# Attention's units and its last steps in another order, on eight cores

**Profile.** The page is one execution under the profiler, slowest core; times in us unless marked ns, Lnnn a source line. Parts: engine busy times, 40 slices in busy tenths (PEclk is TensorE's granted clock), DMA queues, the critical chain, the costliest instruction groups (busy, mean ns, idle before and its releaser), DMA issues.

```text
span 141.7 us, 3178 instructions; the slowest of 8 cores (133.0 to 141.7 us)
## 1 busy us (share of the span) xinstructions
PE 134.4 (95%) x1079; PEld 126.6 (89%) x1079; DVE 100.0 (71%) x272; ACT 115.5 (81%) x248; POOL 100.0 (71%) x81
## 2 busy tenths in 40 slices
PE   7897899998999999999999999999999999999991
PEld 5575687775999999999999999999999999999990
DVE  0499999986388965866565787677656766866682
ACT  4469999956799979998989799989888989897650
POOL 4447799973199997697868687978776888777200
PEclk9999999999999888888888888888888888888899
DMA  5549940442036777463997554646564646000001
GB/s 93 145 104 273 225 163 0 123 124 93 0 108 137 209 207 193 141 199 43 228 304 216 160 176 148 196 135 190 141 208 127 196 140 199 0 0 0 0 5 37
DMA packets 8792, 19.08 MB, mean 135 GB/s; under 512 B 1216, under 2 KB 3016, under 8 KB 8776
## 3 DMA queue, kind: packets, MB, share of 16 engines
q1 hardware_dynamic: 8776, 18.87, 47.3%
HBM read 18.73 MB, written 0.14 MB: 133 GB/s over the span
## 4 chain that ended last, share of the span: by engine, by line
PE 84%; DVE 8%; DMA 3%; POOL 1%; issue 1%; SPq 1%; ACT 0%; ACTq 0%
PE bank L900 16%; PE bank L903 16%; PE bank L901 16%; PE bank L920 8%; PE bank L927 8%; PE bank L921 8%; PE bank L788 4%; PE bank L808 3%; DMA ctx_sb<-in_ctxT 3%; PE bank L776 2%; DVE qkpack L471 2%; DVE bank L524 2%; POOL qhead L201 1%; DVE rspread L562 1%; PE bank L833 1%
## 5 line engine op out<-in xcount | busy, mean ns | idle before, releaser
L296 POOL TENSOR_TENSOR wlo<-wraw,whi 128x768 fp32r<-128x768 f32 (+1 forms) x44 | 80.7, 1834 | 21.8 <-ACT whi L432 21.1
L672 DVE SCALAR_TENSOR_TENSOR bank<-bank,wbias,gact 128x256 f32<-128x256 f32 x84 | 37.3, 488 | 30.4 <-ACT gact L410 30.1
L900 PE MATMUL bank<-xhi,whi 128*128 128x256 f32 x172 | 52.1, 303 | 0.0
L903 PE MATMUL bank<-xlo,whi 128*128 128x256 f32 x172 | 52.1, 303 | 0.0
L901 PE MATMUL bank<-xhi,wlo 128*128 128x256 f32 x172 | 52.0, 302 | 0.0
L410 ACT ACTIVATE gact<-bank,wbias 128x256 f32<-128x256 f32 x88 | 37.3, 479 | 12.4 <-PE bank L903 12.4
L900 PEld LDWEIGHTS bank<-xhi,whi 128*128 128x128 f32 x172 | 37.3, 217 | 0.1
L903 PEld LDWEIGHTS bank<-xlo,whi 128*128 128x128 f32 x172 | 37.4, 217 | 0.0
L901 PEld LDWEIGHTS bank<-xhi,wlo 128*128 128x128 f32 x172 | 37.3, 217 | 0.0
L432 ACT ACTIVATE whi<-wraw 128x768 fp32r<-128x768 f32 (+1 forms) x41 | 34.9, 851 | 0.0
L689 DVE TENSOR_TENSOR hlo<-bank,hhi 128x512 fp32r<-128x512 f32 x40 | 27.3, 683 | 0.2
(11 more groups left out here) (120 smaller groups left out, 131.4 us busy)
## 6 DMA issues: line engine op xcount, KB each, us to landing
wraw<-in_wpair SPq DMA_DIRECT2D x40, 384.0 KB, 3.4
wraw<-in_wlast SPq DMA_DIRECT2D x4, 320.0 KB, 2.8
mixb<-shares SPq DMA_DIRECT2D x1, 512.0 KB, 5.8
mask_sb<-in_mask SPq DMA_DIRECT2D x2, 128.0 KB, 3.5
x<-in_x SPq DMA_DIRECT2D x1, 128.0 KB, 2.7
w<-in_wts SPq DMA_DIRECT2D x1, 128.0 KB, 3.3
ctx_sb<-in_ctxT SPq DMA_DIRECT2D x1, 128.0 KB, 4.0
w<-in_wts SPq DMA_DIRECT2D x2, 64.0 KB, 3.4
```

Of the source, the lines that this page charges most:

```text
L296: pool.tensor_tensor(lo[:, 0:w], raw[:, 0:w], hi[:, 0:w].bitcast(F32), ALU.subtract).then_inc(s_w, 1)
L672: ins = dve.scalar_tensor_tensor(out=dst, in0=src, scalar=bias, in1=gate, op0=ALU.add, op1=ALU.mult)
L900: pe.matmul(dst, hi, xhi[:, :], start=True, stop=False)
L903: return pe.matmul(dst, hi, xlo[:, :], start=False, stop=True)
```

**Old kernel.**

- median of 3 runs: 143.66 us (143.15 to 144.16)
- the profiled execution: 143.56 us, span of its slowest core 141.7 us
- spans of the cores: 140.8 to 141.7 us (cores 0 to 3), 133.0 to 133.4 us (cores 4 to 7)
- mean granted TensorE clock: 0.872 to 0.879 (cores 0 to 3), 0.976 to 0.979 (cores 4 to 7)
- PE, PEld busy: 134.4 us (95%), 126.6 us (89%)
- ACT, DVE, POOL busy: 115.5 us (81%), 100.0 us (71%), 100.0 us (71%)
- chain that ended last: PE 84%, DVE 8%, DMA 3%

**Task.**

```python
x = x + attention(layernorm(x), ctx, ctx, mask)       # 16 heads, DK = 8
#   scores = q k^T / sqrt(DK), -inf where mask == 0; softmax over the keys; p v; times wo^T, + bo
x = x + ffn(layernorm(x))                             # E = 4 experts, 128 -> 2730 -> 128
#   logits = x router_w; the two largest, softmaxed, are the shares of the experts
#   expert e: (silu(x gate_w[e] + gate_b[e]) * (x up_w[e] + up_b[e])) down_w[e] + down_b[e]
```

**Change tried.** In the unit loop the four scores are issued first, and then the eight transpositions of unit u-2. The last units' sums are inverted as eight columns into a new buffer and then copied, repeated, to the one that is transposed; this stands ahead of both divisions on VectorE. The copy of the last unit's first half goes from VectorE to ScalarE. On TensorE the second small transposition of the values stands between the last unit's two halves, both output transpositions stand ahead of the last unit's values, and of the two products that add up to the second output tile the order is turned.

```diff
--- before.py
+++ after.py
@@ -86,7 +86,7 @@
         qkpack = sb("qkpack", [P, G, 2, S], F32R)
         qhead = sb("qhead", [P, G, HG, S], F32R)
         vaug = sb("vaug", [P, QT, HEADS, VW])
-        probsum = sb("probsum", [P, DIRECT, HG])
+        probsum, rsum = sb("probsum", [P, DIRECT, HG]), sb("rsum", [P, DIRECT, HG])
         rspread = sb("rspread", [P, HG, DIRECT, VW // DIRECT])
         negtop = [sb(f"negtop{r}", [P, HG]) for r in range(4)]
         prob = [sb(f"prob{r}", [P, HG, S]) for r in range(2)]
@@ -161,7 +161,8 @@
         s_sc, s_top, s_exp, s_pt = sem("scores_done"), sem("top_made"), sem("probs_made"), sem("probs_transposed")
         s_pt0, s_pt1, s_pv = sem("half0_copied"), sem("half1_copied"), sem("values_weighted")
         s_ov, s_ovt, s_rden, s_onat = sem("ov_copied"), sem("ov_transposed"), sem("rden_made"), sem("onat_made")
-        s_spread_r, s_inv, s_od = sem("inverses_spread"), sem("inverses_copied"), sem("last_units_divided")
+        s_rsum, s_spread_r, s_inv, s_od = (sem("last_sums_inverted"), sem("inverses_spread"), sem("inverses_copied"),
+                                           sem("last_units_divided"))
         s_ot, s_oT0, s_oT1 = sem("o_transposed"), sem("oT_copied_first"), sem("oT_copied_second")
         s_wo, s_x1 = sem("wo_done"), sem("x1_made")
         s_stat2, s_var2, s_rstd2, s_xn2 = sem("stats2_made"), sem("variance2_made"), sem("rstd2_made"), sem("xn2_made")
@@ -388,6 +389,8 @@
                     half0(u - 1)
                 if u >= 1:
                     half1(u - 1)
+            act.wait_ge(s_pt0, UNITS - 1)
+            half0(UNITS - 1)
             half1(UNITS - 1)
             act.wait_ge(s_ot, 1)
             act.activation(oT[:, 0:P], oT_bank[0][:, 0:P], ACT.Copy).then_inc(s_oT0, 1)
@@ -559,8 +562,10 @@
 
             def invert_sums():
                 dve.wait_ge(s_exp, 2 * UNITS)
-                dve.reciprocal(rspread[:, :, :, :], probsum[:, :, :].rearrange("p d j -> p j d").unsqueeze(3)
-                               .to_broadcast([P, HG, DIRECT, VW // DIRECT])).then_inc(s_rspread, 1)
+                dve.reciprocal(rsum[:, :, :], probsum[:, :, :]).then_inc(s_rsum, 1)
+                dve.wait_ge(s_rsum, 1)
+                dve.tensor_copy(rspread[:, :, :, :], rsum[:, :, :].rearrange("p d j -> p j d").unsqueeze(3)
+                                .to_broadcast([P, HG, DIRECT, VW // DIRECT])).then_inc(s_rspread, 1)
 
             def add_residual(t):
                 dve.wait_ge(s_wo, t + 1)
@@ -588,10 +593,9 @@
             copy_ov(0)
             half0(UNITS - 2)
             copy_ov(1)
-            divide(0)
             invert_sums()
-            half0(UNITS - 1)
-            divide(1)
+            for qt in range(QT):
+                divide(qt)
             divide_direct()
             for t in range(QT):
                 add_residual(t)
@@ -831,11 +835,11 @@
                 if qt == 0:
                     pe.wait_ge(s_exp, 2 * UNITS - 1)
                 return pe.matmul(wo_bank[qt][:, 0:P], oT[:, qt * P:(qt + 1) * P], w4[:, 3, :],
-                                 start=qt == 0, stop=True)
+                                 start=True, stop=qt == 0)
 
             def project_direct():
                 pe.wait_ge(s_od, 1)
-                return pe.matmul(wo_bank[1][:, 0:P], odiv[:, :], wo_sb[:, :], start=True, stop=False)
+                return pe.matmul(wo_bank[1][:, 0:P], odiv[:, :], wo_sb[:, :], start=False, stop=True)
 
             def transpose_xn2(qt):
                 pe.wait_ge(s_xn2, qt + 1)
@@ -848,8 +852,8 @@
             for u in range(UNITS):
                 for half in range(2):
                     score(u, half)
-                    if u >= 2:
-                        transpose_probs(u - 2, half)
+                for half in range(2 if u >= 2 else 0):
+                    transpose_probs(u - 2, half)
                 if u == 0:
                     project_values()
                     pe.wait_ge(s_pack, packed(1, 1))
@@ -863,18 +867,18 @@
                 transpose_probs(UNITS - 2, half)
             weigh_values(UNITS - 3)
             transpose_ov(0)
-            for half in range(2):
-                transpose_probs(UNITS - 1, half)
+            transpose_probs(UNITS - 1, 0)
             transpose_ov(1)
-            transpose_o(0)
+            transpose_probs(UNITS - 1, 1)
             weigh_values(UNITS - 2)
             spread_inverses()
+            for qt in range(QT):
+                transpose_o(qt)
             weigh_values(UNITS - 1)
             pe.wait_ge(s_wo_in, 16 * (1 + HG))
             project_out(0).then_inc(s_wo, 1)
-            transpose_o(1)
-            project_direct()
-            project_out(1).then_inc(s_wo, 1)
+            project_out(1)
+            project_direct().then_inc(s_wo, 1)
             keep_warm(TAIL_WARM, inverse_bank)
             def route(t):
```

**Estimate beforehand.** The prediction took the unit loop as balanced over TensorE, VectorE and ScalarE, its chain over TensorE, the end of attention over VectorE, the feed-forward part TensorE's. Sum: 143.66 - 0.35 - 0.2 = 143.1 us, range 142.3 to 144.0.

**Effect.** Change in run time: +0.73%.

The changed kernel took 144.58 us (median of 12 runs, 144.16 to 145.72) against 143.54 us for the kernel before (12 runs beside it). The ratio is 1.0073, with a 95% interval of 1.0048 to 1.0097, so about 1.04 us were lost where 0.5 us were expected to be won. In this comparison TensorE was granted a mean clock of 0.88 to 0.90 on all eight cores of the changed kernel, and of 0.87 to 0.88 on four and 0.98 on the other four cores of the profiled run before, so the 1.04 us may hold a part that is the clock's. The experiments met two other chips, which granted nearly the full clock, so ratios and lengths inside attention are compared, not totals. Where one die of a run fell back in clock (in the last two experiments), only the cores at a mean clock above 0.98 are taken.

The account below looks back on a forecast made before the run.

Parts of the forecast that it names:

- The unit loop is balanced over three engines: Unit loop, 16 to 24 us: TensorE, VectorE and ScalarE all busy, so one engine's gain is taken back by the next.
- the term of 0.2 us (range 0.1 to 0.3): Unit loop: four scores, then eight transpositions in a row save 0.02 to 0.05 us in each of six full units.
- The reciprocal over eight columns and a plain repeating copy should take about half of the 0.86: End of attention, VectorE: the new inversion takes about half of the 0.86 us of the old repeated reciprocal.
- the term of 0.35 us for the end of attention: End of attention: the time taken off the sum for reaching the first gate product 0.3 to 0.4 us earlier.
- The copy of the last unit's first half moves to ScalarE, which has room: End of attention: the 0.56 us copy leaves VectorE; ScalarE takes it, partly in its 0.39 us of waiting.
- The last values 0.2 to 0.4 us earlier, 0.3 to 0.4 us at the first gate product: End of attention: last values start 0.2 to 0.4 us earlier; with one projection less behind them, first gate product 0.3 to 0.4.
- The way to a slower time that was named: Later transpositions delay VectorE's copy, 0.1 us in each of six units, and ScalarE's extra copy delays the last values: 144.1 us.

Follow-up runs that it names:

- the last two experiments: The kernel before with the new unit order alone, and the changed kernel again, on a third chip: median core spans 131.4 and 132.4 us, against 131.6 before.

**Why the prediction was wrong.**

The main cause: the repeating copy that the change puts in place of a 128-column reciprocal reads and writes SBUF, and it didn't finish until a subtraction of GpSimd's, begun 0.20 us earlier, had ended. It took 1.70 us where it takes 0.23 us with GpSimd idle and 0.29 us with its source in PSUM. With the rest of the change kept and the old reciprocal put back, the ratio to the kernel before was 0.9966 (interval 0.9928 to 1.0004), on another chip, instead of 1.0073.

The Trainium skill states this behaviour in "SBUF — State Buffer", section "Who interferes with whom": a copy on VectorE in a mode with two ports takes a pair of ports that it shares with GpSimd, whoever comes first has the pair for its whole instruction, and the other one "fully blocks". The traces agree: copies ended 0.08 and 0.09 us behind the subtraction, whether they had started 0.20 or 0.76 us after its start (1.70 and 1.15 us long), and the copy from PSUM wasn't held. Which mode the copy ran in, no trace shows.

Step by step:

- The unit loop is balanced over three engines, and a unit costs nearly the same in either order: right in its reason, but the term of 0.2 us (range 0.1 to 0.3) was several times too large. From unit 3's first score to the start of unit 6's transpositions it was 10.71 to 10.74 us before, and 10.69 to 10.70 us both with the whole change and with the new unit order alone: 0.02 to 0.04 us. The unit order alone left the median span of the cores at full clock at 131.4 against 131.6 us, a difference that is within their scatter.
- "The reciprocal over eight columns and a plain repeating copy should take about half of the 0.86": this is the step that failed. As work it was right, 0.20 + 0.23 us with 0.03 us between them is 0.46. But the price was taken from the short instructions of VectorE around it, and most of those read PSUM. The profile before showed a subtraction of GpSimd's from 28.78 to 30.60 us, across the whole of the old reciprocal (29.29 to 30.23), and the step never asked which of VectorE's instructions can run beside it. From the start of the reciprocal to the end of the copy it took 28.50 to 30.44 us, 1.94 us, so the term of 0.35 us for the end of attention became a loss of 0.93 us.
- The copy of the last unit's first half moves to ScalarE, which has room: right. The two copies ran 28.95 to 30.05 us without a gap, and with the inversion unheld they were early enough.
- The last values 0.2 to 0.4 us earlier, 0.3 to 0.4 us at the first gate product: near as a mechanism, and hidden by the copy. From the start of unit 6's transpositions to the first gate product it was 8.82 us before, 9.75 us with the change, 8.71 us with the old reciprocal in the new order, and 8.49 and 8.50 us with the copy unheld, by an idle GpSimd or by PSUM. So 0.32 us was there, and 0.93 us was lost instead. The last values, counted from the same start, came 1.08 us later with the change and 0.17 us earlier with the sums in PSUM, a little less than expected.
- Of the copy's 1.47 us over its own 0.23, 9.75 - 8.49 = 1.26 us reached the first gate product; the rest fell into time in which TensorE was still at work on unit 6. The feed-forward part behind it gave nothing back that shows: the whole lost 1.04 us in the first comparison, and the cores at full clock 0.8 us.
- Putting the inversion ahead of both divisions made it dearer. At its old place in the kernel before, behind the first division, the same pair of instructions cost 0.51 us up to the first gate product (9.33 against 8.82 us; the whole took 0.4 us more, ratio 1.0029, interval 0.9995 to 1.0064). There 1.06 us of GpSimd's subtraction were left when the copy started, and 1.62 us in the changed kernel.
- The way to a slower time that was named, VectorE's copy waiting for later transpositions and ScalarE's second copy delaying the last values, did not happen. That its 144.1 us lies nearer to the measured 144.58 us than the forecast does is luck. The range ended at 144.0 us because no term of the sum could become much dearer than its own work.

**What to carry to other kernels.**

An SBUF to SBUF copy on VectorE isn't a cheap instruction while GpSimd runs long ones: price it as its own work or, if that is longer, what may be left of GpSimd's instruction (its whole length was 1.82 us here), and look at what GpSimd does in just that stretch before moving one onto the path. Replacing a slow instruction by a short one and a copy pays when the copy's source is in PSUM, or when the other engine can be kept idle for it; either made the end of attention 0.2 us shorter than the one reciprocal did (8.49 and 8.50 against 8.71 us), and no loss elsewhere was seen. A held instruction looks long, not late: the wait is inside its duration in the profile, so a mean far above the work of its shape is the sign. The proof is an end that stays with the other engine's end when the start is moved.

**What the runs showed of the hardware.**

- VectorE's reciprocal of 128 repeated floats from SBUF to SBUF took 0.94 to 0.95 us beside GpSimd's subtraction, whether it started 0.51 us behind it or 0.03 us ahead of it, and was not held; the copy of the same shape was held at both places. Its price goes by columns: 0.20 us for 8, 0.94 us for 128, so about 6 ns a column.
- Unheld, the copy of 128x128 floats was a little faster from SBUF (0.23 us) than from PSUM (0.29 us). The faster form is the one that can be held.
- GpSimd's subtraction took 1.82 us with VectorE's copy waiting, and 1.82 us with VectorE's reciprocal or PSUM copy running beside it: all of the wait was on one side.
- TensorE's transpositions and fp32r scores follow each other about as fast in both groupings: four scores and eight transpositions took 0.44 + 0.44 + 0.24 + 0.44 = 1.56 us interleaved and 0.67 + 0.87 = 1.54 us in rows.
